# Cache gathers paced by memsets instead of by landings, with the first distances and matches moved behind other work

**Trace summary.** The page is one execution under the profiler, slowest core; times in us unless marked ns, Lnnn a source line. Parts: engine busy times, 40 slices in busy tenths (PEclk is TensorE's granted clock), DMA queues, the critical chain, the costliest instruction groups (busy, mean ns, idle before and its releaser), DMA issues.

```text
span 127.1 us, 3055 instructions; the slowest of 8 cores (122.1 to 127.1 us)
## 1 busy us (share of the span) xinstructions
PE 103.5 (81%) x1050; PEld 73.0 (57%) x1050; DVE 88.0 (69%) x292; ACT 76.1 (60%) x204; POOL 69.9 (55%) x93
## 2 busy tenths in 40 slices
PE   6967699499999999720999577759886899999991
PEld 6855396275686686510487354436454656777770
DVE  4975954978989999994024873878976637766440
ACT  3107935696889878640013499998957409659402
POOL 7787106348533273586844889888889984000000
PEclk9999999959999999999599999999999859999999
DMA  1595699975888999877430111111111013001002
GB/s 23 165 318 185 204 216 317 288 200 155 228 201 157 354 341 331 267 214 240 109 110 1 41 25 35 55 43 46 28 37 40 28 41 89 12 0 42 4 0 83
DMA packets 12129, 16.75 MB, mean 132 GB/s; under 512 B 3200, under 2 KB 8295, under 8 KB 12115
## 3 DMA queue, kind: packets, MB, share of 16 engines
q1 hardware_dynamic: 9235, 11.16, 28.2%
q0 software_dynamic: 2448, 5.00, 15.5%
q10 hardware_dynamic: 432, 0.41, 1.1%
HBM read 13.14 MB, written 4.85 MB: 142 GB/s over the span
## 4 chain that ended last, share of the span: by engine, by line
DMA 38%; POOL 24%; PE 18%; issue 13%; ACT 2%; DVE 2%; POOLq 1%; ACTq 0%; DVEq 0%
DMA kv_area<-in_cache,orig_idx 28%; POOL kv_area L357 17%; POOL idle_area L384 6%; PE psum L624 4%; DMA r_blk_i<-in_table_r,r_row 3%; PE psum L581 3%; DMA kv_area<-new_rows,new_idx 3%; DMA xt_area<-in_xT 2%; PE psum L601 2%; PE psum L570 2%; PE psum L626 2%; DMA const<-in_const 2%; PE psum L427 2%; ACT xt_area L1103 1%; PE psum L629 1%
## 5 line engine op out<-in xcount | busy, mean ns | idle before, releaser
L357 POOL DMA_INDIRECT kv_area<-in_cache,orig_idx x22 | 23.6, 1072 | 26.4 <-DMA kv_area<-in_cache,orig_idx 15.9
L427 PE MATMUL psum<-first,xt_area 128*128 128x256 f32 x128 | 32.2, 403 | 5.0 <-ACT y_area L968 2.1
L427 PEld LDWEIGHTS psum<-first,xt_area 128*128 128x128 f32 x128 | 24.3, 197 | 12.2 <-issue 4.9
L357 POOL DMA_INDIRECT kv_area<-new_rows,new_idx x22 | 23.1, 1051 | 6.8 <-issue 3.5
L1103 ACT ACTIVATE xt_area<-xt_area,neg_max 128x176 f32<-128x176 f32 x32 | 13.8, 432 | 10.4 <-DVE neg_max L893 10.4
L968 ACT ACTIVATE y_area<-psum 128x512 f32<-128x512 f32 x16 | 9.4, 590 | 11.3 <-PE psum L427 11.3
L905 DVE TENSOR_SCALAR normed<-xt_area,p_inv 128x176 f32<-128x176 f32 x32 | 12.0, 415 | 0.6
L557 PE MATMUL psum<-const,kv_area 128*128 128x128 f32 x22 | 6.4, 306 | 6.4 <-DMA kv_area<-new_rows,new_idx 5.1
L581 PE MATMUL psum<-const,normed 128*128 128x128 f32 x72 | 11.3, 284 | 0.4
L384 POOL MEMSET idle_area<- 128x512 f32 x21 | 11.4, 542 | 0.0
L893 DVE CUSTOM_DVE_ANT_0 xt_area<-psum,pen_area 128x176 f32<-128x176 f32 x32 | 9.6, 338 | 2.3 <-PE psum L570 1.9
(11 more groups left out here) (125 smaller groups left out, 192.3 us busy)
## 6 DMA issues: line engine op xcount, KB each, us to landing
xt_area<-in_xT SPq DMA_DIRECT2D x16, 256.0 KB, 5.7
new_rows<-kv_o SPq DMA_DIRECT2D x8, 512.0 KB, 5.2
late<-in_late SPq DMA_DIRECT2D x1, 768.0 KB, 12.3
x_own<-in_x_own SPq DMA_DIRECT2D x1, 512.0 KB, 10.1
out<-y_area SPq DMA_DIRECT2D x4, 128.0 KB, 1.8
kv_area<-in_cache,orig_idx POOLq DMA_INDIRECT x22, 5.0
kv_area<-new_rows,new_idx POOLq DMA_INDIRECT x22, 2.7
first<-in_first ACTq DMA_DIRECT2D x1, 256.0 KB, 6.1
```

The lines of the kernel that those rows point to most:

```text
L357: g.indirect_dma_start(dst, None, src, bass.IndirectOffsetOnAxis(ap=idx, axis=0), bounds_check=rows - 1, oob_is_err=False).then_inc(sem, 16)
L427: last = mm(bank[r % 2][:, 2 * KV * i:2 * KV * (i + 1)], xt[r % XT_RING][:, c, P * i:P * i + P], wkv[:, c, :], start=c == 0, stop=c == DC - 1)
```

**Timings so far.**

| what | before |
|---|---|
| median of 3 runs | 129.48 us |
| profiled execution, its time | 128.87 us |
| its span on the slowest core (core 4) | 127.1 us |
| busy share: PE, DVE, ACT, POOL | 81%, 69%, 60%, 55% |
| chain that ended last | DMA 38%, POOL 24%, PE 18% |
| cache gathers from issue to landing, median | 5.0 us |
| DMA share of 20 to 30, 30 to 40, 40 to 50, 50 to 57, 57 to 62 us | 0.82, 0.84, 1.03, 0.80, 0.67 |
| last scaling of keys by DVE, start and duration | 56.51 us, 0.69 us |
| store of keys and values issued between 56.5 and 59 us, to landing | 3.8 us |
| indices of the new rows, start and duration | 57.92 us, 0.18 us |
| late weights (768 KB), issue to landing | 12.3 us |
| PE: last product of x1, start and duration | 52.71 us, 2.05 us |

**Reference program.**

```python
# x [128, 32, 256]; kv = itok_B_37_3939; table = itok_Bx257_0_4111
x = x + einsum('bct,bcd->bdt', x, w0[cond])                  # layer 0
# layer 1: attention over a paged cache
q, k, v = rope(rms(x Wq^T)), rope(rms(x Wk^T)), x Wv^T       # v without rms and rope
pos = kv[:, None] + arange(T)
blk = take_along_axis(table, pos // 16, axis=1)
k_blocks = k_blocks.at[blk, :, pos % 16, :].set(k)           # rows of all batches are written,
v_blocks = v_blocks.at[blk, :, pos % 16, :].set(v)           # the later one wins
k_all, v_all = k_blocks[table], v_blocks[table]
allowed = (kpos <= pos) & (kpos > pos - 128)
x = x + (softmax(where(allowed, q k_all^T / 16, -inf)) v_all) Wo
x = x + x W2^T + ((x A[a]^T) B[a]^T) * scaling[a]            # layer 2
x = x + einsum('bct,bcd->bdt', x, w3[sub]) + side[sub][:, :, None]   # layer 3
```

**Patch.** GpSimd no longer waits for landings between cache gathers. After most gathers it writes a 512-column memset (`pause`), after gather 12 the multiply of `side_l` as before, after gathers 15 and 16 (16 and 17 before) the adds to the tail weights; gather 21 has nothing behind it. One semaphore counts all landings, and one wait for all 22 stands ahead of the second pass. On ScalarE the distances of the first four chunks move from ahead of the fifth bank's copy (`move_y(4)`) to behind that copy and `move_kv(1)`. On VectorE the first two matches of group 1 move behind that group's products with the tables.

```diff
--- before.py
+++ after.py
@@ -44,7 +44,7 @@
 ROUNDS = TILES // 2
 GROUPS = TILES // BPT
 PAIR = 2 * P
-XT_RING, Y_RING, KV_RING, MISS_RING, FLYING = 8, 8, 4, 6, 3
+XT_RING, Y_RING, KV_RING, MISS_RING = 8, 8, 4, 6
 RT = TILES + OT
 BD = 2 * OT
 BIG = 1 << 20
@@ -275,7 +275,7 @@
         names = """ints_in more_ints_in first_in const_in more_const_in grid_in wq_in late_in sel_in x_own_in mat_gath own_gath side_gath mat_turned own_eye
             own_ints_in own_out own_in bd_clear ones_set pad_clear w_row_ready r_row_ready blk_copied w_blk_in r_blk_in dve_step w_diag_ready
             r_col_ready side_ready w_bc_done w_bc_moved blk_done side_done blk_ready w_key_ready bias_ready miss_done met_done
-            orig_ready new_idx_ready angles_ready sines_done tables_ready gains_ready
+            orig_ready orig_in new_idx_ready angles_ready sines_done tables_ready gains_ready
             mid_ready warmed pen_sq pen_ready y_done y_moved l0_done kv_moved sq_done ms_done root_done kv_step k_turned k_summed k_scaled paced
             x1_done x1_moved q_done q_sq_done q_ms_done q_root_done q_step q_scaled q_turned q_ready q_tr_done q_moved
             w2_eye kt_done kt_moved s_done shifted_done exp_done inv_done norm_done pt_done pt_moved shared_pt_moved av_done o_moved tail_done
@@ -283,7 +283,6 @@
         S = {n: ctx.enter_context(nc.semaphore(n)) for n in names}
         xt_in = [ctx.enter_context(nc.semaphore(f"xt_in{n}")) for n in range(XT_RING)]
         kv_out = [ctx.enter_context(nc.semaphore(f"kv_out{n}")) for n in range(KV_RING)]
-        orig_in = [ctx.enter_context(nc.semaphore(f"orig_in{n}")) for n in range(FLYING)]
         new_in = [ctx.enter_context(nc.semaphore(f"new_in{n}")) for n in range(NCH)]
         out_done = [ctx.enter_context(nc.semaphore(f"out_done{n}")) for n in range(2)]
 
@@ -387,24 +386,23 @@
             pool.wait_ge(S["orig_ready"], 1)
             pool.wait_ge(S["mat_turned"], 1)
             for c in range(NCH):
-                if c >= FLYING:
-                    pool.wait_ge(orig_in[c % FLYING], 16 * (c // FLYING))
-                gather(kv_g[:, c, :], cache_rows, orig_idx[:, c:c + 1], CACHE * BLK, orig_in[c % FLYING])
+                gather(kv_g[:, c, :], cache_rows, orig_idx[:, c:c + 1], CACHE * BLK, S["orig_in"])
                 if c == 12:
                     pool.wait_ge(S["side_gath"], 16)
                     pool.wait_ge(S["sel_in"], 16)
                     g.tensor_tensor(side_l[:, :].rearrange("b (j t) -> b j t", j=BPT), sel[0:OWN, SEL["side_p"]].rearrange("b (j t) -> b j t", j=BPT),
                                     side_rows[:, None, :].broadcast_to([OWN, BPT, T]), op=ALU.mult).then_inc(S["side_ready"], 1)
-                if c in (16, 17):
-                    if c == 16:
+                elif c in (15, 16):
+                    if c == 15:
                         pool.wait_ge(S["late_in"], 16)
                         pool.wait_ge(S["more_const_in"], 16)
-                    half = c - 16
+                    half = c - 15
                     g.tensor_tensor(tail[:, half, P * half:P * half + P], tail[:, half, P * half:P * half + P], ident,
                                     op=ALU.add).then_inc(S["w2_eye"], 1)
-
-            for n in range(FLYING):
-                pool.wait_ge(orig_in[n], 16 * len(range(n, NCH, FLYING)))
+                elif c < NCH - 1:
+                    pause()
+
+            pool.wait_ge(S["orig_in"], 16 * NCH)
             pool.wait_ge(S["new_idx_ready"], 1)
             for n in range(KV_RING):
                 pool.wait_ge(kv_out[n], kv_stores(n, GROUPS))
@@ -841,12 +839,14 @@
             writer_values()
             for n in range(GROUPS):
                 matches = [c for c in range(NCH) if MATCH_GROUP[c] == n]
-                for c in matches[:1]:
+                for c in matches[:1] if n > 1 else []:
                     match(c)
                 squares(n)
-                for c in matches[1:2]:
+                for c in matches[1:2] if n > 1 else []:
                     match(c)
                 turn_keys_in_parts(n)
+                for c in matches[:2] if n == 1 else []:
+                    match(c)
                 if n == 0:
                     rows_to_fetch()
                 for c in matches[2:3]:
@@ -1033,6 +1033,9 @@
                     spread_blocks()
                 if s in MIX_AT:
                     move_kv(group_at(s))
+                if s == LOOKUP_AT + 1:
+                    for c in [c for c in range(NCH) if MATCH_GROUP[c] == 1]:
+                        miss_by(c)
                 if s == LOOKUP_AT:
                     act.wait_ge(S["w_bc_done"], 1)
                     s_.activation(w_bc[:, :, :], bank[7][:, 0:WS * P].rearrange("p (j b) -> p j b", j=WS)[:, 0::2, :], ACT.Copy).then_inc(S["w_bc_moved"], 1)
@@ -1050,7 +1053,7 @@
                     if n == 1:
                         act.wait_ge(S["own_gath"], 32)
                         s_.activation(own_mat_rows[:, :, 0::T + 1], own_mat_rows[:, :, 0::T + 1], ACT.Identity, bias=1.0).then_inc(S["own_eye"], 1)
-                    for c in [c for c in range(NCH) if MATCH_GROUP[c] == n + 1]:
+                    for c in [c for c in range(NCH) if n and MATCH_GROUP[c] == n + 1]:
                         miss_by(c)
                     if n in PEN_STEPS:
                         square_distances(PEN_STEPS.index(n))
```

**Outcome.** The kernel now needs 5.0% less time.

The kernel takes 123.32 us (median of 4 runs, lowest 122.53), before 129.63 us (a fourth run is added to the three above): ratio 0.950, 95% interval 0.943 to 0.958.

What follows compares the result with a forecast made beforehand. The prediction took GpSimd's order of gathers, not TensorE, to bound the kernel where the change acts. Its sum was 129.5 - 6.5 + 0.5 = 123.5 us; it predicted 123.6 us, range 121.8 to 126.3.

Steps and rivals of the forecast that it cites:

- the 19.2 us of waits between cache gathers: GpSimd's queue: cache gathers wait for earlier landings; without these waits new rows are gathered from about 62, not 68.56 us.
- the adds to the tail weights done by 51 us: GpSimd's queue: the adds, which held TensorE for 5.6 us, finish by 51 us, ahead of TensorE's arrival at 54.8 us.
- one saving of 6.5 us: Attention's two inputs, new rows and queries, move by nearly the same amount; 6.5 us is taken off 129.5 us once.
- The cadence of gather and memset: GpSimd in the second pass: about 1.7 us for each of 22 chunks, followed by attention and unchanged.
- The forecast's rival: Unlimited gathers slow late weights and activation loads; gather 16 waits until about 53 us: 128 us; chance of within 2% 0.11.
- The late weights: Weights the add behind gather 15 needs: issued at 35.8 us, landing at 48.1 us, the add coming at about 47.5 us.
- the queries' term: TensorE's query path: with the tail's adds done before TensorE arrives, the queries come about 5.5 us earlier.
- the order's term: Moved distances and matches take perhaps 1.3 us of TensorE's 2.1 us wait on ScalarE's fifth bank, keeping the last store off the path.
- the DMA term: More gathers fly at once over DMA engines already 80 to 100% busy from 20 to 57 us: a cost of 0.5 us.

Runs made afterwards that it cites:

- the order alone: Against the kernel before, only the moved distances (ScalarE) and matches (VectorE) are kept, GpSimd's landing waits and adds as before: 128.82 us, median of four runs.

**Why the prediction was right, and where steps of it missed.**

The forecast was 123.6 us (121.8 to 126.3); the kernel took 123.32 us, against 129.63 us before, ratio 0.950 (0.943 to 0.958).

**The main cause is the removed wait for landings in GpSimd's queue.** The forecast had the 19.2 us of waits between cache gathers shrink so that the second pass, the gathers of new rows, starts near 62 instead of 68.56 us. It starts at 61.92 to 63.39 us on the eight cores, before at 64.44 to 70.04. With the landing waits put back in place of the memsets, and all else of the change kept, the ratio to before is 1.009 (0.987 to 1.031): the gain is gone. Cores 4 to 7, which stall in neither kernel, give the price of these waits alone: with them the second pass starts at 65.39 to 65.73 us and the cores end at 122.2 to 122.4 us, with the change at 61.92 to 62.67 and 118.6 to 118.9 us. With the waits put back beside the memsets the second pass starts at 66.96 to 71.51 us, and cores at a granted clock of 0.90 or more end no sooner than before the change. With GpSimd's part of the change alone the ratio is 0.963 (0.954 to 0.972).

**The gain needs two paths, and both hang on that queue.** The forecast had the adds to the tail weights done by 51 us and ahead of TensorE; they ended at 50.56 us, and TensorE no longer waited. With the adds moved behind the last cache gather, the second pass started at 61.34 to 62.88 us, as early as with the change, but the queries came at 72.27 to 74.58 us, and the lowest run took 127.78 us where the kernel before took 129.01: some 1.2 us of 6 left. The forecast counted both shifts as one saving of 6.5 us and not as a sum, which was right.

**A step that was sized too small: the queries 5.5 us earlier, by the wait of 5.6 us for the adds alone, so that both inputs move by nearly the same amount.** On core 4, the slowest before, the first query transposes moved by 11.0 us (72.72 to 61.73), while the second pass moved by 6.4 us (68.56 to 62.12). Over the cores the transposes came at 61.73 to 63.35 us, before at 68.29 to 74.28. Three shares make up nearly all of the 11.0 us: TensorE reached its last product of x1 3.7 us sooner (52.71 to 48.98); the 5.6 us wait was gone; and the four tail products took 1.46 instead of 2.90 us, because the granted clock under them was 1.00 where it had been 0.50 after the wait. The forecast had no term for the first and the third. It cost the sum nothing: before, the queries came up to 5.2 us after the first gather of new rows, and the time from that gather to the end was the same, so it was the second pass that set the saving.

**What follows is a constant.** From the first gather of new rows to the end of a core's span there were 56.2 to 58.5 us before and 55.5 to 57.8 us after. The cadence of gather and memset, 1.7 us for each of 22 chunks, was taken over unchanged.

**The step that missed: more gathers at once would only crowd the DMA engines, and cost 0.5 us.** For cores 4 to 7 that was about right: with GpSimd's part of the change alone, their last scaling of keys came at 55.14 to 56.65 us, before at 54.18 to 56.51, some 0.8 us later in the mean, which two profiles hardly settle. On cores 0 to 3 it was not: 55.85 to 58.37 us, before 58.21 to 63.50. The forecast was read from core 4 alone. On cores 0 to 3 of the kernel before, ScalarE had idled 5.6 to 11.8 us without a releaser; one such stretch, of 4.6 us on core 1, began after the product that ScalarE was to read had ended; with the change that idle time is zero on all cores. On core 1 this delay, through the last store, is what held the second pass until 68.07 us, and not a cache gather. The slowest core, core 4, had none of it. Waiting for landings releases gathers in bursts, 1.26 to 1.31 us apart, and the memsets keep them 1.65 us or more apart. What gathers so close together cost was shown by leaving the memsets out: 144.1 us, and with memsets of 128 columns, 1.39 us apart, 141.22 us. Ending the stalls gains nothing by itself: with the landing waits and the memsets together they are gone but for 2.6 us on one core, and the kernel is no faster than before. But the spacing is what allows the landing waits to be dropped. The forecast's rival, unlimited gathers that slow the late weights until 53 us, is what happens without memsets on the stalled cores, though by the stalls: on core 3 the late weights were issued only at 51.68 us, and the adds started at 60.22 us.

**The moved distances and matches** were forecast to save 1.3 us of projections that stay off the path. TensorE's wait of 2.1 us for ScalarE's fifth bank is gone, and its last product of x1 starts 1.9 us sooner in the mean than with GpSimd's part alone (48.98 to 50.62 us instead of 50.33 to 53.62), so the term was sized too small. Whether it stays off the path is not settled: the full change stands at 0.950 and GpSimd's part alone at 0.963, some 1 to 2 us more, but the intervals overlap; the order alone took 127.03 to 129.42 us in three runs, where the kernel before took 129.01 us at its lowest.

**The late weights** were ready in time, as forecast: issued at 34.4 us on core 0, where the add followed gather 15 without a wait; on the other cores it waited 1.06 us at most.

So the total of 123.6 us is close partly by luck: the queries' term and the order's term were too small, the DMA term was right on one die and had the wrong sign on the other, and hardly any of these errors shows in the sum, because on the slowest core the landing waits alone set the second pass.

What remains open: why ScalarE stands still. In the kernel before, on core 1, the product it reads had ended at 27.68 us and it started at 33.05 us, and the profile names no releaser. A late semaphore and late instructions could look alike. Without memsets TensorE too issued single products with gaps of up to 1.6 us that the profile puts down to issue (core 3, 39 to 44 us), while the DMA share was 0.45 between 30 and 40 us. By the Trainium skill, "DMA: Bandwidth & Descriptors", section "Queues, rings and completion order", a DMA engine takes turns between its queues a packet at a time, and one of its sets of queues is internal to the runtime, with refills among its traffic. Were these refills of instructions, a crowd of gathers could delay them. The traces do not bear this out: the profile lists packets of the kind "instruction", but none between 27 and 34 us on core 1 of the kernel before and none between 37 and 46 us on core 3 without memsets, which take in a standstill each. Nor would it explain why four cores of one die stall and the other four do not.

**What to carry to other kernels.**

Where transfers are issued from an engine's own queue, a wait for an earlier landing delays all that stands behind it, small operations on another path too; look for both before counting the gain. A fixed spacing can replace such waits, but it must be priced from both sides: here memsets that keep gathers 1.7 us apart gave 123.3 us, 1.39 us apart gave 141.2 us. A wait in front of TensorE can cost more than its length: here 5.57 us of waiting were followed by products at a granted clock of 0.50, 1.44 us longer. Read every core before forecasting: the slowest one may be slow for another reason than its neighbours.

**What the runs showed of the hardware that I had not expected.**

- Indirect gathers of 128 rows of 1 KB, issued 1.27 to 1.39 us apart beside loads and stores, made ScalarE idle for 9 to 22 us in total on the four cores of one die, with nothing to wait for that the profile names, while the other die's four cores ran as fast as ever (in the kernel without memsets 116.9 to 119.4 us beside 132.5 to 139.5 us). At 1.7 us apart it did not happen in the profile of the change; with GpSimd's part alone one core had 1.9 us of it, and with the landing waits beside the memsets one core had 2.6 us.
- A bound of six gathers in flight left the time at 142.84 us: on the stalled cores it made them wait 0.3 us at most.
- The stall kept to one die: in all six runs of the kernel without memsets, and of that with six in flight, cores 0 to 3 were the long ones; in all six with memsets of 128 columns it was cores 4 to 7. Each of these three kernels ran on a chip of its own, so whether the chip or the kernel chooses the die is not shown.
- A wait of 5.57 us in front of TensorE was followed by products at a granted clock of 0.50: 2.90 us for four of them instead of 1.46 us. In the kernel with the adds last it was the same after 8.63 us.
